# A perceiver block with eight experts: how TensorE goes from one expert's job to the next

**Profile.** The page is one execution under the profiler, slowest core; times in us unless marked ns, Lnnn a source line. Parts: engine busy times, 40 slices in busy tenths (PEclk is TensorE's granted clock), DMA queues, the critical chain, the costliest instruction groups (busy, mean ns, idle before and its releaser), DMA issues. The chain is left out here.

```text
span 1825.4 us, 27192 instructions
## 1 busy us (share of the span) xinstructions
PE 1701.0 (93%) x10906; PEld 1427.8 (78%) x10906; DVE 850.8 (47%) x1590; ACT 676.0 (37%) x1304; POOL 293.3 (16%) x249
## 2 busy tenths in 40 slices
PE   7999999999999999999999679874999989989996
PEld 6888888888888888888887557663888878879885
DVE  4343434434334344343433866554656447446731
ACT  5333333333333333333333334333545335334521
POOL 4210111101111011110100213445110011110101
PEclk9999999999999999999999889885999999999998
DMA  6500811001110111101024501114746345446611
GB/s 232 199 27 30 142 53 50 25 35 50 53 50 20 40 50 53 50 18 42 4 76 149 176 24 40 40 35 134 243 142 206 114 127 193 132 114 188 214 33 20
DMA packets 54091, 165.37 MB, mean 91 GB/s; under 512 B 10580, under 2 KB 10964, under 8 KB 53376
## 3 DMA queue, kind: packets, MB, share of 16 engines
q1 hardware_dynamic: 38032, 131.88, 21.2%
q0 software_dynamic: 15888, 31.19, 7.5%
HBM read 143.54 MB, written 55.64 MB: 109 GB/s over the span
## 5 line engine op out<-in xcount | busy, mean ns | idle before, releaser
L406 PE MATMUL psum<-ctx,Wk 128*128 128x512 f32 x1536 | 385.0, 399 | 0.0
L406 PE MATMUL psum<-Wv,ctx 128*128 128x512 f32 x1536 | 368.7, 389 | 0.0
L406 PEld LDWEIGHTS psum<-Wv,ctx 128*128 128x128 f32 x1536 | 288.3, 188 | 59.9
L406 PEld LDWEIGHTS psum<-ctx,Wk 128*128 128x128 f32 x1536 | 279.2, 188 | 55.5
L406 PE MATMUL psum<-xgT,Wh 128*128 128x256 f32 (+2 forms) x1536 | 273.8, 330 | 23.0 <-issue 23.0
L406 PEld LDWEIGHTS psum<-xgT,Wh 128*128 128x128 f32 x1536 | 243.3, 195 | 45.3 <-issue 25.6
L870 DVE SCALAR_TENSOR_TENSOR kT<-psum,bkc,kT 128x512 fp32r<-128x512 f32 x128 | 96.0, 750 | 387.9 <-ACT kT L1237 387.9
L747 PE MATMUL psum<-Wh,hs 128*128 128x512 f32 x1056 | 260.5, 392 | 0.1
L747 PEld LDWEIGHTS psum<-Wh,hs 128*128 128x128 f32 x1056 | 194.2, 188 | 37.0 <-DVE hs L1126 0.2
L1237 ACT ACTIVATE kT<-psum,bkc 128x512 fp32r<-128x512 f32 x128 | 88.3, 690 | 247.5 <-PE psum L406 247.4
L1403 ACT ACTIVATE gl<-psum,b1c 128x256 f32<-128x256 f32 (+2 forms) x128 | 71.1, 555 | 270.9 <-PE psum L406 269.3
(11 more groups left out here) (146 smaller groups left out, 1766.6 us busy)
## 6 DMA issues: line engine op xcount, KB each, us to landing
raw<-in_W SPq DMA_DIRECT2D x128, 512.0 KB, 3.7
expert_rows<-in_spare_rows SPq DMA_DIRECT2D x16, 1042.0 KB, 7.9
raw<-in_ctxT SPq DMA_DIRECT2D x32, 512.0 KB, 4.0
xg<-expert_rows POOLq DMA_DIRECT2D x32, 256.0 KB, 3.7
low_parts<-Olo POOLq DMA_DIRECT2D x32, 128.0 KB, 2.3
oT<-low_parts SPq DMA_DIRECT2D x8, 512.0 KB, 5.1
out_x<-x SPq DMA_DIRECT2D x12, 256.0 KB
xs<-in_x SPq DMA_DIRECT2D x4, 512.0 KB, 6.7
```

The lines of the kernel that those rows point to most:

```text
L406: mm = pe.matmul(dst, l, r, start=n == 0, stop=n == len(pairs) - 1)
```

**Old kernel.**

- time, median of 3 runs: 1828.1 us (1827.56 to 1829.45)
- the profiled execution's own time: 1827.18 us
- its span in the profile: 1825.4 us
- TensorE (PE) busy: 1701.0 us, 93%
- VectorE (DVE) busy: 850.8 us, 47%
- ScalarE (ACT) busy: 676.0 us, 37%
- GpSimd (POOL) busy: 293.3 us, 16%
- up products of the jobs (L406, xgT by Wh): 1536 matmuls, 273.8 us busy, 23.0 us idle before them
- down products of the jobs (L747): 1056 matmuls, 260.5 us busy, 0.1 us idle before them

**Task.**

```python
def block(x, ctx):                       # x: 16 x 64 x 512, ctx: 16 x 512 x 512
    x = x + cross_attention(layernorm(x), ctx, ctx)   # 16 heads of 64
    x = x + self_attention(layernorm(x))              # 16 heads of 32, rotary
    x = x + experts(layernorm(x))
    return x

def experts(xf, W1, b1, W2, b2, Wr, br):  # 1024 tokens, 8 experts, 512 -> 2048 -> 512
    logits = xf @ Wr + br
    weights = softmax(where(logits >= second_largest(logits), logits, -inf))   # two experts a token
    h = gelu(einsum('td,edh->eth', xf, W1) + b1)
    expert_out = einsum('eth,ehd->etd', h, W2) + b2
    return einsum('etd,te->td', expert_out, weights)
```

**Change tried.** On TensorE alone, the nested branches around the eight jobs are replaced. Each job's code, in each width, ends with its own test of the next expert's count and jumps to the next job's code in the right width; after the last expert it jumps to the end. The widths of an expert now lie in the order NARROW, MIDDLE, WIDE. The jobs themselves, the part for more than 512 rows behind them, and the branches of the other engines are as they were.

```diff
             for c in range(CH):
                 turn_rows(0, c)
+
+
+            only = [mybir.EngineType.PE]
+
+            def go_on(q, place):
+                if q == E:
+                    pe.br("jobs_done")
+                else:
+                    pe.br_cond(rows_of[q] <= NARROW, f"job{q}_{NARROW}", f"over_narrow_{place}")
+                    with nc.body(f"over_narrow_{place}", valid_engines=only):
+                        pe.br_cond(rows_of[q] <= MIDDLE, f"job{q}_{MIDDLE}", f"over_middle_{place}")
+                    with nc.body(f"over_middle_{place}", valid_engines=only):
+                        pe.br(f"job{q}_{WIDE}")
+
+            go_on(0, "first")
             for q in range(E):
-                with pe.If(rows_of[q] > NARROW):
-                    with pe.If(rows_of[q] > MIDDLE):
-                        job(q, WIDE, q + 1 < E)
-                    with pe.Else():
-                        job(q, MIDDLE, q + 1 < E)
-                with pe.Else():
-                    job(q, NARROW, q + 1 < E)
+                for width in (NARROW, MIDDLE, WIDE):
+                    with nc.body(f"job{q}_{width}", valid_engines=only):
+                        job(q, width, q + 1 < E)
+                        go_on(q + 1, f"{q}_{width}")
+            nc.switch_bb("jobs_done")
             with pe.If(rows_of[E] > WIDE):
                 for c in range(CH):
                     turn_rows(E, c)
```

**Effect.** The edit hardly moved the run time (-0.23%).

The kernel with the change takes 1825.95 us (median of 20 runs, 1821.14 to 1831.03); the kernel before, in 20 runs beside them, 1829.78 us. The ratio is 0.9977, with a 95% interval of 0.9969 to 0.9984: 3.8 us less, where 12.1 us were forecast. The time lies above the range. (A ratio here can differ by up to 0.0004 from the quotient of the two medians, which is 0.9979 in this case.)

The account below looks back on a forecast made before the run. TensorE was taken to bound the kernel, from the first expert's matrices to the last. Shorter gaps, 10.0 us, plus slow starts gone, 5.1, minus new jumps, 3.0, gave 12.1 us less: 1816.0 us, range 1810 to 1822 us.

Parts of the forecast that it names:

- the idle time between jobs is jumps: TensorE's seams before the change: idle time read as none, one (1.26 and 1.78 us), two (4.17) or three jumps (5.69, 5.45).
- a jump is worth its gap: At TensorE's seams: with one jump each, the three long gaps become 1.78 us, 10.0 us less in all.
- the two seams from narrow to wide would gain a gap: TensorE now jumps there where it fell through: about 1.5 us each, 3.0 us more.
- the slow starts behind the long gaps: First three narrow products after each long gap: 6.33 us at clock 0.69 against 4.60 at 1.00; removal saves 5.1 us.
- all of it lies on TensorE's path: First expert's matrices to last: TensorE bounds the kernel, other engines wait for it, so the end moves 12.1 us earlier.
- The sum of TensorE's own terms: All seams between jobs: 10.0 + 5.1 - 3.0 = 12.1 us less, giving 1816.0 us.
- the jump from a wide job to the narrow one just behind it: Seams from wide to adjacent next narrow job: if jumping over a few instructions costs nothing, another 3.6 us goes.

**Why the prediction was wrong.**

The forecast was 1816.0 us, 12.1 us less; the change brought 3.8 us (1829.78 to 1825.95, ratio 0.9977). **The main cause: VectorE has nested branches of its own, and once TensorE's were gone, VectorE ended last behind the two wide jobs.** There TensorE waited 2.37 and 7.25 us for `hs`, the split hidden features that VectorE makes for the down products, where before it waited for VectorE at no seam (a seam is the passage from one job to the next; the jobs ran as middle, narrow, wide, narrow, wide, narrow, narrow, middle). With VectorE's branches replaced in the same way, the kernel took 1810.93 us, 16.0 us less than the kernel before in the same series, and these two waits were 0.57 and 0 us; with ScalarE's replaced instead of VectorE's it took 1822.89 us against 1826.96, no better than the change alone. A third new wait, 0.97 us behind the first, middle job, belongs to both engines: it stayed with VectorE's branches replaced (0.97) and with ScalarE's (0.98), and was gone with both (one trace each).

Most of what was missing lies at one seam, the second from a wide to a narrow job. By the forecast's terms it should have lost 5.4 us (the gap from 5.45 to 1.78 us, and a slow start of 1.7); measured from one job's last down products to the next job's, it grew by 1.2 us (58.84 to 60.02). That is 6.6 of the 9.1 us between the forecast's 12.1 and the 3.0 us that all seven seams lost in these two traces.

- *That the idle time between jobs is jumps.* Right. In the kernel before, the code of one expert lies as wide, middle, narrow; to reach a narrow job, TensorE jumps three times from a wide job, twice from a middle one, once from a narrow one. The gaps were 5.69 and 5.45, 4.17 and 1.78 us. With one jump they were 0, 0, 0 and 2.03 us.
- *That a jump is worth its gap, 1.26 to 1.78 us.* Mis-sized. By the trace the gap is only what the work in TensorE's queue doesn't cover. Counted from the end of VectorE's last split of `hs` in the old job, the last thing that TensorE's instructions wait for there, to the next job's first matmul, the kernel before took 4.59 us for one jump (1687.94 to 1692.53), 8.72 us for two (1345.88 to 1354.60), and 11.94 and 11.70 us for three (1485.93 to 1497.87, 1629.71 to 1641.41). Divided by the jumps, that is an estimate of about 4 us for each. The queued matmuls covered 2.8 us of it behind a narrow job, 4.55 us behind a middle and 6.25 us behind a wide one. With that, one jump behind a wide or middle job should leave no gap, and it left none, where 1.78 us were forecast. This reading of the gaps fits the two traces and was not tried by itself.
- *That the two seams from narrow to wide would gain a gap of about 1.5 us.* Right: 1.89 and 1.33 us. From one such job's last products to the next job's, 2.2 and 1.6 us were added.
- *That the slow starts behind the long gaps, 1.7 us each, would go.* They went where TensorE ran on: the first products of the narrow jobs behind the middle and the first wide job took 4.47 us at a granted clock of 1.00, against 6.03 and 6.27 us. Behind the second wide job the fall of the clock only moved: TensorE was idle 7.25 us later on, and the next products ran at 0.72. With VectorE's branches replaced too, the clock was 1.00 there as well.
- *That all of it lies on TensorE's path, so that the end follows.* This step failed. Before, TensorE's gaps and VectorE's ran at the same time. At the second seam from wide to narrow VectorE took its first input 2.05 us after that was ready (1644.82 to 1646.87), and `hs` was there (1647.61) only 0.47 us before TensorE took it up: there was next to no slack between the two engines. The trace of the kernel before thus held the limit, under a wait that was put down to ScalarE's `gl`, though ScalarE had long been done. Replacing only VectorE's and ScalarE's branches, with TensorE's kept, was worth nothing either (1826.96 us on both sides, ratio 0.9997).
- *The sum of TensorE's own terms*, 12.1 us, or 15.7 us if the jump from a wide job to the narrow one just behind it costs nothing. With VectorE out of the way, 16.0 us were measured. That 15.7 comes so near is partly luck: no gap was left behind the middle job either, where 1.78 us were counted, and waits of 0.97 and 0.57 us for `hs`, which the sum does not have, took about as much back.

The Trainium skill describes a mechanism that would make such gaps on its page "Runtime: NRT & Kernel Launch", section "Instruction fetch mechanics": instructions are fetched in order and ahead, and a taken branch to a place outside what is held must fetch it by DMA first. The traces agree in kind: no gap at the two seams from narrow to wide while the code ran on into the next job, 1.89 and 1.33 us there once it jumped. That fetching is what takes the time was not tested here. The page "Advanced Engine Details and Errata" of the Trainium skill, section "Control Flow Timing", states about 51 ns for a branch that is always taken and 108 ns for one that compares. Here one jump left TensorE idle for 1.10 to 2.03 us behind a narrow job, and costs some 4 us by the estimate above, so for jumps between jobs the measurement decides.

**What to carry to other kernels.**

When several engines walk through the same branches, each has idle time of its own at about the same moment, and shortening one can merely show the next: in this kernel TensorE alone gave 3.8 us, VectorE and ScalarE alone gave 0, TensorE and VectorE together gave 16.0. Before pricing a gap on one engine, look at what each of the others does in those microseconds, and compare the end of the input with the start of the instruction that takes it; where a wait is named after an engine that was done 2 us earlier, as VectorE's was after ScalarE here, the waiting engine itself may be the late one. And one jump on TensorE left no gap behind the 27 or 36 last matmuls of a middle or wide job, and 1 to 2 us behind the 18 of a narrow one; read as an estimate, the gap is the jump less the work still queued.

**What the runs showed that was not expected.**

- A jump on TensorE from a wide or middle job to the next narrow job left no idle time (4.47 us for 36 matmuls right behind the old job's last), while from a narrow job it left 1.10 to 2.03 us in the runs with one jump.
- VectorE's three jumps cost very different times at two seams of the same kind: 2.80 us idle behind the first wide job and 7.68 us behind the second; with ScalarE's branches replaced, 2.51 and 8.39 us. The second seam was the slow one in both traces, and in the kernel before it was slow as well (7.83 us, with its input ready 2.05 us earlier, while at the first seam VectorE started 0.04 us after its input was there). It could be where the code lies; no run tested this, and it stays open.
- Much the same idle time from narrow to narrow had two outcomes: 2.03 us in the kernel after was followed by 36 matmuls in 6.03 us at a granted clock of 0.71, while 1.78 us in the kernel before, and 1.10, 1.14 and 1.44 us in three of the others, were followed by 4.54 to 4.55 us. Why stays open.
